# The first query stack and the first key stack spread by products with ones instead of a trip through DRAM, in an attention and feed-forward kernel

### What does this kernel compute?

```python
def attention(x, cond, ...):                    # x 2 x 1024 x 256, cond 2 x 154 x 192, 16 heads of 16
    q = (x @ q_w + q_b)                         # by heads
    k, v = split(cond @ kv_w + kv_b)            # by heads
    attn = softmax(q * scale @ k.T)
    return (attn @ v) @ proj_w + proj_b
def ffn(x, W_r, W_k, W_v, mu_r, mu_k):
    xr = mu_r * x + (1 - mu_r) * x_prev         # x_prev: the row before
    xk = mu_k * x + (1 - mu_k) * x_prev
    return sigmoid(xr @ W_r.T) * (square(relu(xk @ W_k.T)) @ W_v.T)
x = x + attention(layernorm(x), ctx, ...)
x = x + ffn(layernorm(x), ...)
```

### Which lines change?

The stacks of tile 0's queries and of batch 0's keys no longer go through DRAM. The columns of the two weights are laid out head by head (`wqh`, `wkh`), their biases enter by a product of one row (`qb`, and inside `k`), and the three bf16 parts are multiplied by matrices of ones and zeros (`sel`) on TensorE: steps `qs` and `kq`, each in four quarters of 32 rows that go to four banks. ScalarE and VectorE copy the results into the stacks (`qse`, `kqe`). Tile 0's splitting is done in two halves. Products with zeros are placed in the order too (`warm`, 20 in all). The loads of the context and of its weight are issued by ScalarE instead of SyncE, the last tile's final addition is done by VectorE instead of GpSimd, and the orders of all engines and all bank places are written anew. The other tiles and batch 1 keep the trip through DRAM.

```diff
 "PE":
-        xt.0 k.0.0 k.1.1 v.1 q.0.0 xt.1 q.0.1 vr.0 q.1.0 k.1.0 q.1.1 k.0.1 xt.2 xt.3 vr.1 q.2.0 q.3.0 xt.4 q.2.1 v.0
-        xt.5 q.3.1 q.4.0 xt.6 q.4.1 q.5.0 q.6.0 q.5.1 max.0.0 q.6.1 max.0.1 max.0.2 xt.7 max.0.3 q.7.0 max.0.4 q.7.1
+        xt.0 qb.1 qb.0 warm.3 q.0.0 q.0.1 k.1.0 k.0.0 xt.1 k.1.1 warm.8 xt.2 kq.0 q.1.0 warm.3 qs.0.0 q.1.1 warm.3 kq.1
+        max.0.0 max.0.1 max.0.2 xt.3 k.0.1 qs.0.1 q.2.0 vr.1 q.2.1 warm.3 xt.4 max.0.3 max.0.4 q.3.0 max.0.5 q.4.0 q.3.1
...
 "SP":
-        x.0 vb wkv cols x.1 x.2 ctx wq x.3 x.4 x.5 wl x.6 x.7 kst.0 qst.0 kld.0 qld.0.0 kst.1 qld.0.1 qst.1 kld.1 qst.2
+        x.0 wq x.1 x.2 cols x.3 x.4 vb x.5 wl x.6 x.7 qst.1 qld.1 qst.2 qst.3 qld.2 mrd.0 qst.4 qld.3 kst.1 mrd.1 qst.5
...
+                if stage == "warm":
+                    for _ in range(s[1]):
+                        nc.tensor.matmul(pv[0][:, :], zeros[:, 0:P], zeros[:, :], start=True, stop=True)
+                if stage in FOURS:
+                    w, m = (0, s[2]) if stage == "qs" else (1, s[1])
+                    n = CPAD if w else TILE
...
+                    for e in range(2):
+                        for a in range(3):
+                            for g in range(QUARTERS):
+                                rows = slice(32 * g, 32 * g + 32)
+                                parts = kparts[rows, 0, a, m, :] if w else qparts[rows, 0, a, m, :]
+                                last = nc.tensor.matmul(bank(*s, g)[0:STACK, e * TILE:e * TILE + n], sel[rows, w, a, e, :], parts,
+                                                        start=(a == 0), stop=(a == 2))
+                                if e == 1 and a == 2:
+                                    fill(last, *s, g)
...
+        def query_rows(eng, copy, m, g):
+            await_bank(eng, "qs", 0, m, g)
+            h = HH * m + 2 * g
+            empty(copy(qstack[0:STACK, 0, h:h + 2, :].rearrange("p e n -> p (e n)"), bank("qs", 0, m, g)[0:STACK, :]), "qs", 0, m, g)
```

More of the change, by code:

```diff
@@ new lines @@
+        sc.6.1.4 vl.2.0 pv.6.0 gt.2.1 xt2.3 pv.6.1 vl.2.1 pj.4.1 gt.3.0 sc.7.0.0 sc.7.0.1 sc.7.0.2 pj.5.0 sc.7.0.3
+        sc.7.0.4 pj.5.1 sc.7.1.0 sc.7.1.1 pv.7.0 sc.7.1.2 sc.7.1.3 ky.3.0 sc.7.1.4 xt2.4 gt.3.1 pv.7.1 ky.3.1 xt2.5
+        vt.7.1 vt.7.0 ky.4.0 vl.3.0 ky.4.1 vl.3.1 gt.4.0 at.7 pj.6.0 gt.4.1 pj.6.1 pj.7.0 ky.5.0 pj.7.1 ky.5.1 vl.4.0
+        gt.5.0 xt2.6 gt.5.1 vl.5.0 vl.4.1 xt2.7 vl.5.1 ky.6.0 gt.6.0 ky.6.1 gt.6.1 ky.7.0 vl.6.0 ky.7.1 vl.6.1 gt.7.0
+        vl.7.0 gt.7.1 vl.7.1
@@ new lines @@
+        mx.5.5 mx.5.6 mx.5.7 mx.5.8 mx.5.9 mx.5.10 mx.5.11 ms.5 pje.1 st2.1 mx.6.0 mx.6.1 mx.6.2 mx.6.3 mx.6.4 mx.6.5
+        mx.6.6 mx.6.7 mx.6.8 mx.6.9 mx.6.10 mx.6.11 mk.1 pje.2 ms.6 st2.2 mx.7.0 rc.3 mx.7.1 mx2.1 mx.7.2 rc.4 mx.7.3
+        mx.7.4 mx.7.5 vg.1 mx.7.6 mk.2 mx2.2 mx.7.7 mx.7.8 mx.7.9 mx.7.10 mx.7.11 ms.7 pje.3 st2.3 rc.5 mx2.3 mk.3 vg.2
+        pje.4 st2.4 pje.5 st2.5 rc.6 mk.4 mx2.4 nr.7.1 nr.7.0 mk.5 vg.3 mx2.5 pje.6 st2.6 pje.7 st2.7 mk.6 mx2.6 vg.4
+        vg.5 mk.7 mx2.7 vg.6 vg.7 ys.7
@@ L102 @@
+        ys.1 an.4 pw2.3 df.3 an.5 ys.2 pw2.4 pw2.5 df.4 an.6 df.5 ys.3 pw2.6 pw2.7 df.6 df.7 ys.4 ys.5 ys.6
     """,
     "SP": """
[L104 to L107 removed]
@@ L108 @@
-        out.2 nst.5.1 nst.5.0 sml.5 nld.5.1 nld.5.0 rst.5 nst.6.0 mrd.7 nst.6.1 rld.5 nld.6.1 sml.6 nld.6.0 out.3 rst.6
-        rld.6 out.4 out.5 out.6 out.7
+        x.0 wq x.1 x.2 cols x.3 x.4 vb x.5 wl x.6 x.7 qst.1 qld.1 qst.2 qst.3 qld.2 mrd.0 qst.4 qld.3 kst.1 mrd.1 qst.5
+        kld.1 mrd.2 qld.4 nst.1.1 nst.1.0 qst.6 qld.5 sml.1 mrd.3 nld.1.0 nld.1.1 nst.2.0 nst.2.1 qst.7 rst.1 sml.2
+        nld.2.0 nld.2.1 rld.1 mrd.4 rst.2 qld.6 out.0 rld.2 nst.3.1 nst.3.0 mrd.5 qld.7 nld.3.1 sml.3 nld.3.0 nst.4.1
@@ L110 @@
+        nst.4.0 rst.3 nld.4.1 sml.4 nld.4.0 rld.3 rst.4 mrd.6 rld.4 out.1 nst.5.0 nst.5.1 sml.5 nld.5.1 nld.5.0 mrd.7
+        rst.5 rld.5 nst.6.1 nst.6.0 out.2 sml.6 nld.6.1 nld.6.0 rst.6 rld.6 out.3 out.4 out.5 out.6 out.7
     """,
@@ L127, with apart @@
 VIA = {T: n for n, T in enumerate(T for T in range(TILES) if T not in TURNED)}
-PARTED = (0,)
+FOURS = ("kq", "qs")
+QUARTERS = 4
+def apart(s):
+    return s[:2] == ("q", 0)
 def steps_of(engine):
@@ L139, in build @@
     USE, turns = {}, [0] * BANKS
-    fills = [s[:2] if s[0] in HALVED else s for s in steps_of("PE") if s[0] in FILLS and not (s[0] in HALVED and s[2])]
-    for s, b in zip(fills, (int(b) for b in "".join(PLACES.split()))):
-        USE[s] = (b, turns[b])
-        turns[b] += 1
+    steps = [("q", 0, s[1]) if s[0] == "qb" else s for s in steps_of("PE") if not apart(s)]
+    fills = [s if apart(s) or s[0] not in HALVED else s[:2] for s in steps if s[0] in FILLS and (apart(s) or s[0] not in HALVED or not s[2])]
+    places = (int(b) for b in "".join(PLACES.split()))
+    for s in fills:
+        for use in [s + (g,) for g in range(QUARTERS)] if s[0] in FOURS else [s]:
+            b = next(places)
+            USE[use] = (b, turns[b])
+            turns[b] += 1
     with ExitStack() as stack:
@@ L159, in build @@
         wq = sb("wq", [P, CC, DIM])
+        wqh = sb("wqh", [P, CC, HEADS, HD])
+        wkh = sb("wkh", [P, 2, HEADS, HD])
         wkv = sb("wkv", [P, 2, 2 * DIM])
@@ L166, in build @@
         cols = sb("cols", [P, 5, CC])
+        vrow = sb("vrow", [1, P, 4, CC])
+        vhead = sb("vhead", [1, 2, CC, P])
+        scales = sb("scales", [1, 2, TILE])
         vbias = sb("vbias", [P, DIM])
@@ L222, in build @@
         cols_in = sem("cols_in")
+        vrow_in = sem("vrow_in")
+        vhead_ok = sem("vhead_ok")
+        wqh_ok = sem("wqh_ok")
+        wkh_ok = sem("wkh_ok")
         wq_in = sem("wq_in")
@@ L309, in await_read, with signals, low_parts, parts_stored @@
             eng.wait_ge(emptied[b], turn + 1)
-        def first_half_landed(eng, T):
-            eng.wait_ge(qfirst_ok, 16 * len(RUNS))
+        def signals(T, m=CC - 1):
+            return m + 1 if T == 0 else CC + T
+        def low_parts(T):
+            return T // 2 + (1 if T % 2 else CC)
+        def parts_stored(eng, T):
+            eng.wait_ge(qd_ok[T % 2], 16 * (T // 2 + T % 2))
         def stack_landed(eng, T):
-            if T in PARTED:
-                first_half_landed(eng, T)
-            eng.wait_ge(qstack_ok[T % QBUFS], 16 * len(RUNS) * (T // QBUFS + 1))
+            eng.wait_ge(qstack_ok[T % QBUFS], 16 * len(RUNS) * (T // QBUFS + (1 if T % QBUFS else 0)))
         def landed(eng, sems, T, transfers=1):
@@ L375, in _ @@
                 if stage == "qld":
-                    landed(sp, qd_ok, T)
+                    parts_stored(sp, T)
                     if T >= QBUFS:
                         await_bank(sp, "sc", T - QBUFS, 1, CHUNKS - 1)
-                    heads = slice(HH * s[2], HH * (s[2] + 1)) if T in PARTED else slice(0, HEADS)
-                    ok = qfirst_ok if T in PARTED and s[2] == 0 else qstack_ok[T % QBUFS]
                     for part, (n, copies) in enumerate(RUNS):
-                        rows = qd[T % 2, part, :, heads].rearrange("d h n -> d (h n)").rearrange("d (o n) -> d o n", o=1)
-                        sp.dma_start(qstack[HD * n:HD * (n + copies), T % QBUFS, heads, :].rearrange("p h n -> p (h n)"),
-                                     rows.to_broadcast([HD, copies, rows.shape[2]])).then_inc(ok, 16)
+                        rows = qd[T % 2, part].rearrange("d h n -> d (h n)").rearrange("d (o n) -> d o n", o=1)
+                        sp.dma_start(qstack[HD * n:HD * (n + copies), T % QBUFS, :, :].rearrange("p h n -> p (h n)"),
+                                     rows.to_broadcast([HD, copies, HEADS * TILE])).then_inc(qstack_ok[T % QBUFS], 16)
                 if stage == "mrd":
@@ L427, in _, with load_context @@
                 if stage == "out":
-                    sp.wait_ge(y_ok, T + 1)
+                    if T < TILES - 1:
+                        sp.wait_ge(y_ok, T + 1)
+                    else:
+                        sp.wait_ge(y_last_ok, 1)
                     sp.dma_start(out_d[T], x_nat[:, T]).then_inc(y_out, 16)
             sp.wait_ge(y_out, 16 * TILES)
+        def load_context(eng, stage):
+            for k in range(2):
+                rows = slice(k * P, k * P + KD[k])
+                if stage == "ctx":
+                    eng.dma_start(ctxT[0:KD[k], k, :], ctx_t[rows, :]).then_inc(wkv_in, 16)
+                else:
+                    eng.dma_start(wkv[0:KD[k], k, :], kv_w[rows, :]).then_inc(wkv_in, 16)
         def scale_attention(eng, api, T):
@@ L492, in _ @@
                     pool.sem_inc(ok, 1)
+                if stage == "bsel":
+                    step(nc.gpsimd.memset(pick[:, :], 0.0))
+                    for g in range(QUARTERS):
+                        step(nc.gpsimd.affine_select(out=pick[:, :], in_=pick[:, :], compare_op=ALU.not_equal, fill=1.0,
+                                                     base=-32 * g, pattern=[[-1, 2 * HD]], channel_multiplier=1))
+                    pool.sem_inc(pick_ok, 1)
```

(152 more changed lines are left out.)

149 lines of the change are left out of this document (73 added, 76 removed), and 3 rows, old and new, of the table PLACES.

### Where does the old version spend its time?

The page is one execution under the profiler, slowest core; times in us unless marked ns, Lnnn a source line. Parts: engine busy times, 40 slices in busy tenths (PEclk is TensorE's granted clock), DMA queues, the critical chain, the costliest instruction groups (busy, mean ns, idle before and its releaser), DMA issues.

```text
span 188.7 us, 4175 instructions
## 1 busy us (share of the span) xinstructions
PE 172.9 (92%) x1520; PEld 118.6 (63%) x1520; DVE 119.3 (63%) x293; ACT 107.1 (57%) x208; POOL 71.0 (38%) x134
## 2 busy tenths in 40 slices
PE   7799998875799989899999999999999899999890
PEld 2366776653465656557777685867568667887780
DVE  2456886389895748696885858667573261837611
ACT  3365854252494676944758584647936866363330
POOL 6759254992040002220234225025500825146422
PEclk9999999997558999999999999999999999999998
DMA  5994285999500725778539438522524330000303
GB/s 135 292 336 152 76 217 122 245 256 185 143 0 5 168 87 118 196 189 207 165 119 203 128 87 179 190 64 62 172 63 143 92 116 4 0 3 0 111 0 111
DMA packets 24699, 24.26 MB, mean 129 GB/s; under 512 B 4936, under 2 KB 23432, under 8 KB 24008
## 3 DMA queue, kind: packets, MB, share of 16 engines
q1 hardware_dynamic: 24680, 24.00, 47.6%
HBM read 14.82 MB, written 8.98 MB: 126 GB/s over the span
## 4 chain that ended last, share of the span: by engine, by line
PE 65%; DMA 13%; DVE 7%; SPq 5%; ACT 4%; issue 3%; POOLq 1%; POOL 1%; DVEq 0%; ACTq 0%
PE bank L783 19%; PE bank L793 9%; PE pv L894 8%; PE bank L850 7%; DMA qstack<-q_parts_d 7%; PE bank L874 7%; DMA q_parts_d<-qparts 4%; PE pv L905 4%; PE bank L774 3%; PE bank L879 2%; DMA ctxT<-in_ctx_t 2%; SPq L384 2%; PE bank L826 2%; PE bank L808 2%; ACT probs L584 1%
## 5 line engine op out<-in xcount | busy, mean ns | idle before, releaser
L716 DVE TENSOR_REDUCE nmax<-bank 128x3 f32<-128x462 f32 (+1 forms) x96 | 52.1, 578 | 25.1 <-PE bank L850 23.7
L584 ACT ACTIVATE probs<-bank 128x512 f32<-128x512 f32 x80 | 45.2, 609 | 15.6 <-PE bank L874 10.9
L850 PE MATMUL bank<-kstack,qstack 96*128 96x154 bf16 x256 | 34.5, 246 | 3.0 <-DMA qstack<-q_parts_d 1.5
L850 PEld LDWEIGHTS bank<-kstack,qstack 96*128 96x128 bf16 x256 | 21.1, 103 | 16.5 <-issue 4.4
L874 PE MATMUL bank<-qstack,kstack 99*128 99x256 bf16 x128 | 24.9, 286 | 1.1 <-DVEq L709 0.6
L441 POOL TENSOR_TENSOR qparts<-qr,qparts 128x512 bf16<-128x512 f32 x7 | 8.1, 1154 | 30.7 <-ACT qparts L568 30.7
L510 POOL TENSOR_TENSOR negm<-mv,minus 128x2 f32<-128x2 f32 x16 | 3.1, 195 | 40.3 <-DVE mv L667 40.0
L894 PE MATMUL pv<-probs,vmain 128*32 128x256 f32 x256 | 17.9, 399 | 0.1
L793 PE MATMUL bank<-xnT,wq 128*128 128x256 f32 x64 | 16.7, 391 | 1.3 <-ACT xnT L554 1.3
L783 PE MATMUL bank<-wr,xr 128*128 128x256 f32 x64 | 16.8, 384 | 0.5 <-DVE xr L754 0.5
L793 PE MATMUL bank<-xk,wk 128*128 128x256 f32 x64 | 17.0, 388 | 0.0
(11 more groups left out here) (82 smaller groups left out, 255.9 us busy)
## 6 DMA issues: line engine op xcount, KB each, us to landing
q_parts_d<-qparts SPq DMA_DIRECT2D x8, 384.0 KB, 3.4
pv_d<-pvout SPq DMA_DIRECT2D x12, 256.0 KB, 2.8
qstack<-q_parts_d SPq DMA_DIRECT2D x7, 384.0 KB, 5.3
x_nat<-in_x SPq DMA_DIRECT2D x8, 256.0 KB, 6.2
out_y<-x_nat SPq DMA_DIRECT2D x8, 256.0 KB, 2.2
qstack<-q_parts_d SPq DMA_DIRECT2D x7, 256.0 KB, 5.7
attn<-pv_d SPq DMA_DIRECT2D x12, 128.0 KB
rbc<-rsums_d SPq DMA_DIRECT2D x12, 128.0 KB
```

The costliest lines, as they stand in the source:

```text
L584: empty(nc.scalar.activation(probs[:, half, c, :, :].rearrange("p a n -> p (a n)"), bank(*scores)[:, :], ACT.Exp), *scores)
L716: empty(nc.vector.tensor_reduce(nmax[:, T % 2, t, h0:h0 + nh], bank(*scores)[:, 0:nh * CTX].rearrange("p (h n) -> p h n", n=CTX), AX_X, AL ...
L850: last = nc.tensor.matmul(bank(*s)[:, k * CTX:(k + 1) * CTX], qstack[0:STACK, T % QBUFS, h0 + k, t * P:(t + 1) * P], kstack[0:STACK, T // ...
```

### How long did it take before?

| what | value |
|---|---|
| time, median of 2 runs | 191.85 us |
| profiled execution: its own time, its span | 190.51 us, 188.7 us |
| TensorE busy (share of the span) | 172.9 us (92%) |
| VectorE, ScalarE, GpSimd busy | 119.3, 107.1, 71.0 us |
| mean granted TensorE clock | 0.961 of full speed |
| shares of the chain that ended last | TensorE 65%, DMA 13%, VectorE 7%, SyncE's queue 5%, ScalarE 4% |
| first product for the maxima starts | 34.47 us |

### Faster or slower?

The changed kernel takes 183.71 us, the median of 11 runs (182.19 to 186.82), beside 193.54 us for the kernel before on the same chip (10 runs, 190.28 to 195.38). The ratio leaves out executions with a lower granted clock, and the profiled execution of the changed kernel (186.38 us, span 184.6 us, mean granted clock 0.982) is such a one: most others of this kernel had a clock of 0.994 to 1.000, so its stretch at half clock between 12 and 25 us is not typical.

A forecast was written before the change was run, and what follows sets the result against it. TensorE, busy 92% of the span, was taken to bound the kernel. Gain 11.6 - 3.6 - 3 - 1 + 0.6 = 4.6 us from 191.85 us gave about 187 us, range 181.5 to 192 us with 8 chances in 10.

The forecast's parts named there:

- Where the gain lies: idle time and half clock of TensorE between 30 and 60 us, 5.7 and 5.9 us.: TensorE between 30 and 60 us: 5.7 us idle and 5.9 us lost to half clock, both taken back, 11.6 us.
- The maxima begin some 15 us earlier: With the first stacks made on the chip, the maxima start some 15 us earlier, with projections as filling behind them.
- Both losses come from the trip through DRAM: Idle time and half clock arise because maxima await keys and queries from DRAM while later tiles' projections are used up.
- 96 products, four abreast, 3.6 us: Small products for the stacks, four at once on separate rows: 24 slots of about 0.15 us, adding 3.6 us.
- The rival in which the quarters run one after another: Row quarters run serially, adding three times 3.6 us; with half clock returning, about 204 us. Slower by over 2%: 0.11.
- The added work: products with ones 3.6 us, zeros 3 us, new waits 1 us: Costs set against the gain: 3.6 us of small products, half the zeros' time on the path, early splitting and copy waits.
- The last addition, 0.6 us less: Final addition, 1.27 us on GpSimd, was to halve on VectorE, winning 0.6 us.
- The half clock returns in new gaps: Part of the strongest way to a slower kernel: 5.9 us lost again, towards about 204 us. Slower by over 2%: 0.11.

### Why was the prediction near, and where its steps missed?

The main cause of the measured 4.1% is the granted clock: with the first stacks made on the chip TensorE no longer stands still in front of the first maxima and so doesn't fall to half clock, there or among the maxima, as the kernel before did (0.50 from 46 to 52 us). Two kernels between the old and the new one show it. With the new order of steps, its loads, zeros and last addition, but the stacks through DRAM as before, the kernel took 189.91 us (ratio to the kernel before 0.9869), and TensorE ran at half clock for some 11 us behind a wait of 4.76 us. With nothing but 20 products with zeros put into that wait, it took 185.85 us (ratio 0.9687): the maxima started no earlier, but the clock held. That step is worth 1.8%, 3.5 us, the largest of the three. The order and what came with it is worth 1.3%. The last step, to the changed kernel at 183.71 us (ratio 0.9585), is 1.0% or 2.0 us; it takes in two swapped loops in the products for the last rows of the values (`vr`), which by the trace save 2.6 us of TensorE's time and have nothing to do with the stacks. So what the stacks on the chip win beyond keeping the clock up isn't shown.

- *Where the gain lies: idle time and half clock of TensorE between 30 and 60 us, 5.7 and 5.9 us.* The place and the two sizes were right, one of them partly by luck. From 30 to 60 us the granted clock rose from a mean of 0.77 to 1.00 and the busy time from 24.3 to 28.7 us. The idle time fell by 5.8 us over the whole span, close to the term, but only 3.1 us of it lie ahead of 60 us; 2.3 us lie between 60 and 165 us, where the forecast had seen nothing to win.
- *The maxima begin some 15 us earlier.* This missed: they start 7.3 us earlier in the profile, at 27.2 us instead of 34.5 us, since the splitting, the copies out of the banks, the zeros and a half clock of its own lie on that way. Without the zeros, and at full clock, they started at 21.8 us. The step didn't carry the sum: with the stacks through DRAM the maxima started at 26.2 us, 8.2 us earlier than before, and that kernel was only 1.3% faster. What counted was what TensorE did ahead of the maxima and between them, and at which clock.
- *Both losses come from the trip through DRAM.* This was half of it. With the trip left in, the new order with its zeros, loads and last addition was already 1.3% faster than the kernel before. And the trip's price was the clock: with the wait filled, the trip itself cost nothing that can be told from the 2.6 us of the swapped loops. Nor was the half clock of the kernel before only a matter of the trip: 20 zeros in its gaps moved the stretch at half clock from about 45 us to 52 us and left the time where it was (ratio 0.9986).
- *96 products, four abreast, 3.6 us.* They took 3.0 us: 24 products of 256 columns take 0.86 us, 0.14 us for each four. The Trainium skill, "TensorEngine Tiling (Array Packing)", section "Theoretical Speedup", gives up to four times for 32 rows; the trace agrees, with 0.036 us a product beside 1.16 us for eight whole ones of as many columns, 0.145 us each. The rival in which the quarters run one after another is out.
- *The added work: products with ones 3.6 us, zeros 3 us, new waits 1 us.* This side of the sum was too large, and it is why 187 us was too high. All work of TensorE at full clock grew by 4.3 us and no more, and idle time showed no new waits in the sum. The term that the forecast lacked is the two swapped loops: 16 products that took 1.85 us take 0.56 us, twice, 2.6 us less in all, while the forecast's gain fell short by 1.6%, 3.1 us. The bias products, 2.1 us, were left out as well. The zeros take 0.22 us each and not 0.3 us; without them the kernel took 182.17 us, so they were not needed; that they cost something isn't clear of the interval.
- *The last addition, 0.6 us less.* VectorE took 0.69 us where GpSimd took 1.27 us.
- *The half clock returns in new gaps.* It did in some executions: in the profiled one between 12 and 25 us, at 3.3 us. It isn't in most others, whose mean clock is 0.994 to 1.000.

Left open: what the swapped loops are worth by themselves, since no run has them alone and the 2.6 us are read from the trace; how much of the gain is due to the loads on ScalarE (187.63 us with them on SyncE, interval of the ratio 0.962 to 0.987); and what the stacks on the chip would give in an order near the old one. The one such order that was tried put the products ahead of the projections and took 209.61 us, with its first maxima at 49.7 us and some 16 us of work lost to a clock below full.

### What carries over to other kernels?

A wait of TensorE costs its own length and the half clock behind it, which here was of the same size: 4.6 us more for the same steps after a wait of 4.76 us. So price both, and look at what TensorE does after the wait, since that is the work that runs slowly. Before a trip through DRAM is rebuilt on the chip, try a cheap stopgap: 20 products with zeros in the wait won 1.8% here. It doesn't help everywhere: the same number of zeros spread over the gaps of the kernel before only moved the half clock, and the changed kernel was no slower without its zeros. Keep independent dense work back to stand between products that pause for another engine, instead of using it all up ahead of them. A step that takes four of six banks at once needs an order made for it: dropped into the old one it cost 9%. And read the whole diff before a gain is given to its headline: two swapped loops made up to a third of this one.

### What did the runs show of the hardware?

The granted clock fell in the first 25 us in some executions of one and the same kernel and not in others: the changed kernel had mean clocks from 0.982 to 1.000 and times from 182.19 to 186.82 us with them, and the kernel before mostly showed means of about 0.943 or about 0.96, with times near 195 us or of 191 to 193 us. Without its zeros the changed kernel was profiled with TensorE busy 10.5 of the 14 us from 16 to 30 us, in many short gaps, at a granted clock of 1.00 all along.

In the products for the last rows of the values, each on a quarter of the array's columns, the order of the quarters counted: 16 products of 64 columns took 1.85 us where each quarter's own stood in a row, and 0.56 us where the quarters alternate, though one of them took 0.23 us either way.
